# Graph attention on eight cores: second row of s kept apart, shorter row chains, five groups of products straight from PSUM, statistics' weights moved to GpSimd, other orders

### Which function is being tuned?

```python
h = x @ W                                          # 8192 x 128
e = leaky_relu((h @ a_src)[:, None] + (h @ a_dst)[None, :], 0.2)
valid = (adj > 0) & (h.sum(axis=1) != 0)[None, :]
att = where(valid, softmax(where(valid, e, -1e9), axis=1), 0.0)
L = valid.sum(axis=1)
top = att.max(axis=1)
att = where(att >= 1e-4, att, 0.0) * L[:, None]
att = where((top > 1e-4)[:, None], att, 0.0)
out = layernorm(x + elu(h + att @ h))
```

### What was edited?

- `copy_s(1)` fills a second half of `s_row` in place of the first; ScalarE's tests of the rows from 768 on read s from PSUM in place of `s_row`, and the row sums of blocks 2 and 3 are turned in an accumulator's bank in place of `rows1`.
- `row_factors` has one step fewer in its chain, and the two sides share an instruction.
- h groups 3, 6, 11, 13 and 15 go from PSUM to both products in one VectorE instruction (`products_ps`); 13 was copied by ScalarE and then multiplied by VectorE, the others took eight ScalarE instructions each.
- The weights of the statistics, and the arguments of the exponentials of a core's own rows, are made by GpSimd in place of VectorE.
- VectorE tests 18 steps in place of 20: four of the 512-wide ones in place of six.
- All three orders are new. Only their first parts are shown.

```diff
-H_ON_ACT = (0, 1, 2, 3, 4, 5, 6, 7, 8, 9, 10, 11, 12, 13, 14, 15)
-PRODUCTS_ON_ACT = (2, 3, 4, 5, 6, 7, 8, 9, 10, 11, 12, 14, 15)
+H_ON_ACT = (0, 1, 2, 4, 5, 7, 8, 9, 10, 12, 14)
+PRODUCTS_ON_ACT = (2, 4, 5, 7, 8, 9, 10, 12, 14)
+DIRECT_PRODUCTS = (3, 6, 11, 13, 15)
-DVE_TESTS = (1, 4, 7, 10, 11, 13, 17, 21, 22, 25, 30, 33, 35, 36, 37, 38, 39, 41, 44, 47)
+DVE_TESTS = (3, 4, 6, 11, 21, 23, 26, 28, 31, 33, 34, 36, 37, 39, 40, 42, 43, 46)
...
-        s_row = sb("s_row", [P, PAIR], fp32)
+        s_row = sb("s_row", [P, 2, PAIR], fp32)
...
-            return rows1 if FIRST[n] >= PAIR else acc_of(tile_of(n, 0))
+            return acc_of(tile_of(n, 0))
...
-                if FIRST[n] < PAIR:
-
-                    wait(pe, acc_summed, tile_of(n, TILES[n] - 1) - 3)
-                else:
-                    wait(pe, upper_act, tests_before((group_of(PAIR) + 1) * NH, False))
-                    wait(pe, zl_ready, n)
+                wait(pe, acc_summed, tile_of(n, 0) - 3)
...
-                source = s_row if pair == 1 and rows.start > 0 else s_rows[pair]
+                source = s_rows[pair]
...
+            def products_ps(p):
+
+                dve.wait_ge(h_ready, p + 1)
+                dve.wait_ge(exps_ready, 1)
+                cols = slice(p * QUAD, (p + 1) * QUAD)
+                h4 = h_bank(p)[:].rearrange("p (c f) -> p c f", f=F).unsqueeze(2).to_broadcast([P, QUAD, 2, F])
+                factor = DB[:, :, cols].rearrange("p s c -> p c s").unsqueeze(3).to_broadcast([P, QUAD, 2, F])
+                vec.tensor_tensor(WBD[:, cols], h4, factor, ALU.mult).then_inc(h_copied_dve, 1)
...
             def arguments():
                 dve.wait_ge(max_ready, 1)
-                vec.tensor_scalar(argB, dmask, dmax[:, 0:1], 0.0, ALU.subtract, ALU.min)
-                after(vec.tensor_scalar(sc, s_own, dmax[:, 0:1], None, ALU.add))
-                after(vec.scalar_tensor_tensor(mrow, sc, SLOPE, sc, ALU.mult, ALU.max))
-                vec.tensor_tensor(argA, sc, mrow, ALU.subtract)
-                vec.scalar_tensor_tensor(argC, sc, SLOPE, mrow, ALU.mult, ALU.subtract).then_inc(args_ready, 1)
-                vec.tensor_scalar(mthr[:], mrow, LNTHR, None, ALU.add)
...
+                vec.tensor_scalar(argB, dmask, dmax[:, 0:1], 0.0, ALU.subtract, ALU.min).then_inc(args_ready, 1)
...
-                vec.tensor_tensor(r[0], z[:, :, 0], own(At, n), ALU.mult)
-                vec.scalar_tensor_tensor(r[1], z[:, :, 1], 1.0 / CNT, own(Ct, n), ALU.mult, ALU.mult
-                                         ).then_inc(row_step, 1)
-                dve.wait_ge(row_step, base + 1)
-                vec.tensor_tensor(r[2], r[0], r[1], ALU.add).then_inc(row_step, 1)
-                dve.wait_ge(row_step, base + 2)
-                vec.tensor_scalar(r[3], r[2], TINY, None, ALU.max).then_inc(row_step, 1)
-                dve.wait_ge(row_step, base + 3)
+                vec.tensor_tensor(both, z[:, :, 0:2], own(sum_scale, n), ALU.mult).then_inc(row_step, 1)
+                dve.wait_ge(row_step, base + 1)
+                vec.scalar_tensor_tensor(r[3], both[:, :, 0], TINY, both[:, :, 1], ALU.max, ALU.add
+                                         ).then_inc(row_step, 1)
...
-                vec.scalar_tensor_tensor(own(FA, n), r[8], 1.0 / (CNT * U_UNIT), own(At, n), ALU.mult, ALU.mult)
-                vec.scalar_tensor_tensor(own(FC, n), r[8], 1.0 / (CNT * L_UNIT), own(Ct, n), ALU.mult, ALU.mult)
+                vec.tensor_tensor(own(FAC, n), r[8].unsqueeze(2).to_broadcast([P, TILES[n], 2]),
+                                  own(out_scale, n), ALU.mult)
...
             gp.partition_all_reduce(dmax[:], dtop[:], P, bass.bass_isa.ReduceOp.max).then_inc(max_ready, 1)
+            pool.wait_ge(max_ready, 1)
...
+            gp.tensor_copy(WS[:, :, SUM_COUNT], valid)
+            after(gp.tensor_scalar(sc, s_own, dmax[:, 0:1], None, ALU.add))
+            gp.tensor_scalar(slow, sc, SLOPE, None, ALU.mult)
+            gp.tensor_scalar(above_zero, sc, 0.0, None, ALU.max)
+            after(gp.tensor_scalar(below_zero, sc, 0.0, SLOPE, ALU.min, ALU.mult))
+            after(gp.tensor_tensor(mrow, above_zero, below_zero, ALU.add))
+            gp.tensor_tensor(argA, sc, mrow, ALU.subtract)
+            gp.tensor_tensor(argC, slow, mrow, ALU.subtract).then_inc(row_args, 1)
+            gp.tensor_scalar(mthr[:], mrow, LNTHR, None, ALU.add)
+            pool.wait_ge(exps_ready, 1)
+            span = SM + SUM_B - SUM_D
+            parts = WS[:, :, SUM_D:SUM_D + 2 * span].rearrange("p c (b j) -> p b c j", b=2)
+            left = DB[:]
+            for part in range(3):
+                after(gp.tensor_copy(parts[:, :, :, part], left))
+                if part < 2:
+                    after(gp.tensor_tensor(rest, left, parts[:, :, :, part], ALU.subtract))
+                    left = rest
+
+            gp.tensor_scalar(WS[:, :, SM + SUM_D:SM + SUM_D + 3], WS[:, :, SUM_D:SUM_D + 3], -V_UNIT / U_UNIT, None,
+                             ALU.mult).then_inc(stat_weights, 1)
...
```

More of the change, by code:

```diff
@@ L136, in graph_attention @@
         valid, dmask = Rr[:, 0, 0:NC], Rr[:, 0, NC:2 * NC]
[L137 removed]
+        sc, mrow, slow, above_zero, below_zero = (Rr[:, 1, k * OWN:(k + 1) * OWN] for k in range(5))
         rest = Y[:, 0, :].rearrange("p (b c) -> p b c", b=2)
@@ L142, in graph_attention @@
         exp_bias = sb("exp_bias", [P, 4], fp32)
-        mthr, At, Ct, FA, FC = (sb(name, [P, OWN], fp32) for name in ("mthr", "At", "Ct", "FA", "FC"))
+        mthr = sb("mthr", [P, OWN], fp32)
+        own_exp, sum_scale, out_scale, FAC = (sb(name, [P, OWN, 2], fp32)
+                                              for name in ("own_exp", "sum_scale", "out_scale", "FAC"))
         DB = sb("DB", [P, 2, NC], fp32)
@@ L301, in products_before @@
         def products_before(p):
-            return sum(q not in PRODUCTS_ON_ACT for q in range(p))
+            return sum(q not in PRODUCTS_ON_ACT and q not in DIRECT_PRODUCTS for q in range(p))
         def main_tiles(n, u, t):
@@ L475, in _ @@
             rows_of_s_again()
-            for q in range(2, 5):
-                rows_of_d(q)
+            rows_of_d(2)
+            rows_of_d(3)
+            rows_of_d(4)
+            rows_of_d(5)
             group_h(0)
-            for q in range(5, 8):
-                rows_of_d(q)
+            rows_of_d(6)
+            rows_of_d(7)
             group_h(1)
             rows_of_s(1)
-            for k in range(2, 8):
-                group_h(k)
+            group_h(2)
+            group_h(3)
@@ L485, in _ @@
+            group_h(4)
             stats(0)
+            group_h(5)
+            stats(1)
+            group_h(6)
+            group_h(7)
+            stats(2)
+            stats(3)
+            stats(4)
             group_h(8)
-            stats(1)
             group_h(9)
-            for k in range(2, 6):
-                stats(k)
+            stats(5)
             group_h(10)
-            group_h(11)
             stats(6)
             stats(7)
+            group_h(11)
             sums_to_rows(0)
+            threshold(0)
@@ L496, in _ @@
             group_h(12)
+            group_h(13)
             stats(8)
-            threshold(0)
-            group_h(13)
             stats(9)
+            main_unit(0, 0)
+            stats(10)
+            main_unit(0, 1)
             group_h(14)
+            main_unit(0, 2)
+            stats(11)
             group_h(15)
[L503 to L510, removed]
@@ L511, in _ @@
-            main(0, 3, 0)
+            main_unit(0, 3)
+            stats(12)
+            main(0, 4, 0)
+            stats(13)
+            stats(14)
+            stats(15)
+            main(0, 4, 1)
             sums_to_rows(1)
-            main(0, 3, 1)
-            main_unit(0, 4)
+            main_unit(0, 5)
             threshold(1)
-            stats(16)
-            main_unit(0, 5)
             main_unit(0, 6)
             main_unit(0, 7)
+            main_unit(1, 0)
+            stats(16)
@@ L520, in _ @@
+            main_unit(1, 1)
             stats(17)
-            main_unit(1, 0)
-            main_unit(1, 1)
             stats(18)
             main_unit(1, 2)
+            main(1, 3, 0)
             stats(19)
-            main_unit(1, 3)
+            main(1, 3, 1)
             stats(20)
             main(1, 4, 0)
-            for k in range(21, 24):
-                stats(k)
+            stats(21)
+            stats(22)
+            stats(23)
             main(1, 4, 1)
@@ L535, in _ @@
             main_unit(1, 6)
-            main_unit(1, 7)
+            main(1, 7, 0)
             stats(24)
+            main(1, 7, 1)
             main_unit(2, 0)
-            main(2, 1, 0)
             stats(25)
-            main(2, 1, 1)
+            stats(26)
+            main_unit(2, 1)
             main_unit(2, 2)
-            stats(26)
-            main_unit(2, 3)
+            main(2, 3, 0)
             stats(27)
-            main_unit(2, 4)
```

(212 more changed lines are left out.)

246 lines of the change are left out of this document (100 added, 146 removed).

### What did one profiled run look like?

One profiled execution on the slowest core, in us unless ns is written; L12 is line 12 of the kernel. 1 busy time (PEld: TensorE's weight loads), 2 busy tenths in 40 slices (PEclk: granted clock), 3 DMA queues, 4 the chain that ended last, 5 costly groups with the idle time before them and its releaser, 6 DMA issues. The chain is left out here.

```text
span 208.2 us, 4747 instructions; the slowest of 8 cores (204.4 to 208.2 us)
## 1 busy us (share of the span) xinstructions
PE 168.2 (81%) x1752; PEld 135.0 (65%) x1752; DVE 172.6 (83%) x394; ACT 181.0 (87%) x504; POOL 11.9 (6%) x29
## 2 busy tenths in 40 slices
PE   1475629857386896968999999989999999999970
PEld 0122418646274785856888877778788888888860
DVE  0159999997799999999999899999999567479454
ACT  2089999999599999999999999999999879999311
POOL 7000100000000000000000000000001001014103
PEclk9999985979669999999999999999999999999996
DMA  3999949689999799991079989553750000000100
GB/s 26 315 316 298 351 156 335 203 234 290 323 315 307 234 310 308 305 301 68 3 217 282 315 261 310 236 205 116 290 203 3 0 17 13 0 16 0 38 3 25
DMA packets 8550, 39.29 MB, mean 189 GB/s; under 512 B 976, under 2 KB 3408, under 8 KB 4432
## 3 DMA queue, kind: packets, MB, share of 16 engines
q1 hardware_dynamic: 8528, 39.00, 58.4%
HBM read 38.47 MB, written 0.52 MB: 187 GB/s over the span
## 5 line engine op out<-in xcount | busy, mean ns | idle before, releaser
L458 PE MATMUL acc<-WBD,T 128*128 128x256 bf16 x512 | 113.0, 273 | 0.0
L595 ACT ACTIVATE above<-rows,tab 128x256 fp8e4<-128x256 f32 x256 | 103.3, 779 | 0.9 <-PE rows L437 0.9
L458 PE MATMUL acc<-WBD,C 128*128 128x256 bf16 x256 | 56.8, 273 | 2.5 <-DVE T L917 2.3
L458 PE MATMUL acc<-WBD,xT_all 128*128 128x256 bf16 x256 | 56.4, 273 | 0.2 <-DVE T L917 0.2
L458 PEld LDWEIGHTS acc<-WBD,T 128*128 128x128 fp8e5 x512 | 50.1, 98 | 5.5
L809 DVE TENSOR_SCALAR V<-adj 128x2048 uint8<-128x2048 int32 x32 | 39.2, 1233 | 2.8 <-DMA adj<-adj 2.3
L582 ACT ACTIVATE C<-rows,tab 128x512 fp8e4<-128x512 f32 x40 | 24.5, 817 | 9.0 <-PE rows L365 9.0
L458 PEld LDWEIGHTS acc<-WBD,C 128*128 128x128 fp8e5 x256 | 25.0, 98 | 8.2 <-issue 2.4
L609 ACT ACTIVATE WBD<-acc,DB 128x128 f32<-128x128 f32 x104 | 29.1, 517 | 0.3 <-PE acc L387 0.2
L387 PE MATMUL acc<-W_sb,xT_all 128*128 128x128 f32 x128 | 22.0, 328 | 8.9 <-ACT WBD L609 8.6
L458 PEld LDWEIGHTS acc<-WBD,xT_all 128*128 128x128 fp8e5 x256 | 25.0, 98 | 4.3 <-issue 0.8
(11 more groups left out here) (95 smaller groups left out, 154.0 us busy)
## 6 DMA issues: line engine op xcount, KB each, us to landing
adj<-adj SPq DMA_DIRECT2D x32, 1024.0 KB, 7.5
xT_all<-xT SPq DMA_DIRECT2D x8, 512.0 KB, 10.4
xN<-x SPq DMA_DIRECT2D x1, 512.0 KB, 12.9
out<-xN SPq DMA_DIRECT2D x8, 64.0 KB, 1.5
accS<-WT SPq DMA_DIRECT2D x1, 64.0 KB, 1.9
W_sb<-W SPq DMA_DIRECT2D x1, 64.0 KB, 6.4
id_sb<-ident SPq DMA_DIRECT2D x1, 64.0 KB, 13.5
a_sb<-a_cols SPq DMA_DIRECT2D x1, 1.0 KB, 1.9
```

What stands on the lines that cost most here:

```text
L458: last = nc.tensor.matmul(acc_of(j)[:, side * 2 * F:(side + 1) * 2 * F], masks[:, i, t * P:(t + 1) * P].bitcast(fp8e5), moving[:, c, side, :],
L595: last = nc.scalar.activation(by_chunk(above[:, k % NA], k)[:, i, :].bitcast(fp8), thr[n][:, 0:BLOCKS[n]], ACT.Relu, scale=-BIG, bias=tab[ ...
```

### What were the times without the change?

| | before |
|---|---|
| median of three runs | 209.78 us |
| span of the profiled execution, slowest core | 208.2 us (cores 204.4 to 208.2) |
| TensorE busy | 168.2 us, 81% |
| VectorE busy | 172.6 us, 83% |
| ScalarE busy | 181.0 us, 87% |
| GpSimd busy | 11.9 us, 6% |

### What did the forecast say?

It took TensorE to bound the kernel from 100 us, ScalarE and VectorE before. Waits of 5.5 us minus 2.3, plus part of 2 us from sooner exponentials, gave about 3 us off: 206.8 us, 80% between 203.6 and 210.2.

### What happened to the run time?

Run time went up by 2.4%.

The kernel after takes 214.79 us (median; 213.88 to 215.55) beside 209.62 us of the kernel before on the same chip: ratio 1.0239, 95% interval 1.0201 to 1.0278. It is slower by 5.2 us where 3 us less was forecast. The span of the profiled execution is 212.0 us (208.2 before). Every compute engine that was to be relieved is relieved: VectorE is busy 168.9 us (172.6 before), ScalarE 176.8 (181.0), while GpSimd has 26.3 (11.9) and TensorE's 168.2 is unchanged.

A forecast was written before the change was run, and what follows sets the result against it.

The forecast's parts named there:

- the products begin within a microsecond of 67.8 us: Ahead of the first threshold: ScalarE's five more tests for four fewer groups, about 1.7 us more, fit its idle 2.35 us.
- The strongest way to the other side: Statistics weights on GpSimd, six dependent passes: if 5 us longer than on VectorE, everything behind comes about 3 us later, 212.5 us.
- the one large fill (3.51 us): GpSimd's single large fill, 3.5 us in the profile rows, cited for the weights' six dependent passes there.
- the relief behind the first product: After the products begin, lighter VectorE and ScalarE remove TensorE's waits: 5.5 us minus 2.3 us put back.
- TensorE's waits of 0.63, 1.84 and 1.40 us: Single waits of TensorE after the products begin, claimed removable with some smaller ones, in all about 5.5 us.
- 5.5 us of waits removed: TensorE after the products begin: total of single and smaller waits that lighter VectorE and ScalarE can remove.
- two h groups now behind the start: Two h groups that stand behind the start of the products put back 2.3 us.
- The exponentials: Ahead of the products: come up to 2 us sooner, as VectorE has a test less ahead; part adds to the gain.
- The chance of 0.17 for slower: Whole kernel: chance given to being slower by over 0.5%, beside 0.68 for faster and 0.15 for within 0.5%.

### Why was the prediction wrong?

**The cause of the measured outcome.** The kernel is 5.2 us slower (209.62 to 214.79 us) because the weights of the row statistics, moved from VectorE to GpSimd, are ready at 44.4 us in place of 34.2, and the work up to the first main product waits for them, much of it because TensorE's new order puts h groups 5 to 7, which the other engines need, behind the first sums that want these weights (the kernel before made them ahead of all sums). With the weights and the arguments of the own rows put back on VectorE, and every other part of the change kept, the kernel takes 206.08 us, 1.7% less than the kernel before.

**The step that failed: "the products begin within a microsecond of 67.8 us".** They begin at 76.5 us. The prediction, which put the first product of masks and h at its old time, summed ScalarE's work ahead of the first threshold and took GpSimd's part as hidden. It is on the path: TensorE stood 9.3 us at the first sums for GpSimd, and ScalarE and VectorE 10.1 and 11.1 us for h groups queued behind those sums. With weights in time they begin at 68.8 us, 1.0 us late (2.0 us by the medians over the eight cores).

**The strongest way to the other side named the right engine and was priced too low.** It was told as six passes for the weights that take 5 us longer on GpSimd and cost 3 us, 212.5 us (3 us on top of the 209.78 of the kernel before would be 212.8). The weights came 10.2 us later and moved the first product by 8.7. The passes themselves were the small part: 4.5 us (39.89 to 44.39) against 2.6 on VectorE. The rest was not in the sum. GpSimd stands for 8.6 us behind its reduction over the partitions, and its order has eight steps for the arguments of a core's own rows ahead of the weights, 6.3 us (33.58 to 39.89), though ScalarE reads their result only at 62.45 us. No run puts these steps behind the weights. Part of the 6.3 us is waiting beside a busy VectorE: steps and weights together take 6.74 us beside an idle one and 10.8 here. None of this could be read from the one large fill (3.51 us) that served as the price. The effect of a delay was mis-sized too: it was taken as partly absorbed, but TensorE's new order puts two sums ahead of h groups that both other engines need. With three h groups moved ahead of the first sums, and the weights as late as ever, the kernel takes 209.00 us in place of 214.79.

**What was right: the relief behind the first product, though not its size.** TensorE's waits of 0.63, 1.84 and 1.40 us are gone. Forecast were 5.5 us of waits removed less 2.3 us for two h groups now behind the start, 3.2 us, and the part of the span behind the first product fell by 4.9 us, from 140.4 to 135.5: TensorE's idle time there fell from 13.0 to 7.0 us, and its busy time rose by 1.0 us only. With weights on VectorE the kernel takes 206.08 us, within 0.7 us of the 206.8 forecast for the whole change, and there luck has a part: 1.7 us more than forecast was won behind the first product, and 1.0 to 2.0 us were lost ahead of it where nothing was to be lost. The exponentials did start 2.3 us sooner (25.63 in place of 27.94 us), but the products began no sooner for it. The chance of 0.17 for slower was too small for a move whose duration on the new engine no row showed.

**What was ruled out.** Products taken from PSUM by VectorE do not cost the time: all five are in the kernel that takes 206.08 us, and with one of them back on ScalarE the kernel takes 217.27 us, and VectorE still stands for 6.3 us, until the first sums at 46.8 us, and for 4.2 us later. The first use of an instruction form on GpSimd does not explain its pause: with the same forms run once early the kernel takes 216.08 us and the pause is 11.6 us. With the reduction replaced by a plain copy the pause is gone and the kernel takes 210.95 us. (In the series of these last two the kernel before took 210.35 us, and 209.6 in the others.)

**Two causes that partly hide each other.** With VectorE held at rest until the weights are made (217.69 us) the pause is still 9.06 us; with the pause gone the same instructions take 16.4 us beside a busy VectorE, and 6.74 us beside an idle one. Taking away either moves the weights by 5.1 or 4.8 us (medians over the eight cores, from 44.4 us). Without both they would be ready at about 30.3 us, 14 us sooner, by an estimate: the sequence starts at 23.6 us where the reduction is a copy (median), and takes 6.74 us. What GpSimd does in the pause stays open. The DMA's two queues for instructions moved 14 and 8 packets with the reduction and 14 and 8 with the copy, so no fetching of code shows there. What the traces do show is where it falls: the maximum itself is out long before (VectorE uses it 0.9 us behind the reduction's listed end at 24.27 us), a cast behind the reduction is listed as run at 24.33 us, and only the next instruction waits.

### What carries over to other kernels?

Before work is given to an idle engine, ask when its result is first wanted and read its duration on that engine from a row of that kind of instruction; an engine with 6% busy time can still be the one that all wait for. In hand-written orders, put work that depends on the slowest new producer behind the work that others wait for: with weights equally late, moving three h groups ahead of the first sums won 5.8 us. In the new engine's own order, put first what is wanted first: here eight steps wanted at 62 us stood ahead of the weights (what their exchange would win was not run). Compare medians over all cores beside the profiled core: for the weights with a copy in place of the reduction they gave 4.8 and 2.6 us sooner. Split the span at the event that the stages share (here the first main product), and a mixed change falls apart into its gain and its loss.

### What did the runs show of the hardware that was not expected?

- Behind a reduction over the partitions, GpSimd lets 7.0 to 9.2 us pass before its second following instruction starts, with VectorE idle, and 7.8 to 12.6 us with VectorE busy (the eight cores of the kernel after; 7.2 to 13.8 us over all four kernels that keep both). A plain copy in its place leaves no pause. It is charged to no engine and shows only as "issue". In the kernel before it was invisible, since GpSimd had nothing to do for the next 131 us.
- GpSimd's instructions on 128x8 elements take 0.20 to 0.32 us while VectorE is idle. A scale of that size that starts while VectorE runs back to back ends 0.1 us after VectorE stops, however long that is: it started at 63.37 us in the kernel after and ended at 66.62, where VectorE's run ended at 66.52, and with three h groups ahead of the first sums it went from 56.53 to 61.32, VectorE's run to 61.22. That makes 3.25 and 4.79 us; its three sisters took 0.23 us each once VectorE had stopped. The Trainium skill ("SBUF — State Buffer", section "Who interferes with whom") has the two engines share a pair of ports, for which they contend when VectorE's instruction has two inputs in SBUF and GpSimd's reads there, or when VectorE's runs in a two-port mode, which holds the pair for the whole instruction. The traces agree that the two contend: 16.4 us beside a busy VectorE and 6.74 us beside an idle one for the same sequence. They differ in the length: a wait of 4.79 us is longer than any one instruction of VectorE in that stretch (the longest 1.36 us), so it spans several. VectorE's own products and masks kept their durations (1.21 to 1.36 us) beside GpSimd, apart from a few such as one subtraction of 1.66 us.
- The Trainium skill ("Perfetto Trace Analysis", section "GPSIMD Engine Instruction") advises timing that engine by the distance between starts; done so here, the first three argument steps behind the pause are 1.32, 1.11 and 0.21 us apart, close to the listed 1.23, 1.13 and 0.24.
